# Picked tiles from TensorE in three edge passes, and norm stages that write the residual's tile in place

## The chip, the cores and the metric

The kernel runs on one core of a Trainium2 chip. The metric is the device time of one execution in microseconds (us). Before the change the median of three runs is 4959.43 us (4954.1 to 4971.25).

## What is computed

A graph of 3125 nodes with 256 features and 50000 edges goes through four layers, each added to its input and normalized per node. Layer 0 is three weighted graph convolutions, layer 1 an edge convolution with a maximum over the edges by `dst`, layer 2 an attention with 8 heads, layer 3 three edge convolutions with a maximum over the edges by `src` and a batch norm:

```python
x = _layernorm(x + L0(x, src, dst, edge_weight, ...))
x = _layernorm(x + L1(x, src, dst, ...))     # e = relu((x[dst]-x[src]) @ th.T + th_b + x[src] @ ph.T + ph_b); segment_max by dst
x = _layernorm(x + L2(x, [src, dst], ...))
x = _layernorm(x + L3(x, src, dst, ...))
# L3, three times: xi, xj = x[src], x[dst]
#   agg = segment_max(relu((xj - xi) @ thetas[l].T + xi @ phis[l].T), src);  x = relu(batch_norm(agg))
```

A term that depends only on the node over which the maximum goes (its "own term") is the same for all its edges, so it is added after the maximum.

## The kernel before

Nodes lie in 25 tiles of 128 (`NT`), the last with 53 rows. Edges are sorted and cut into 128 chains of 392 (`ET`), one chain a partition; step t of all chains is a tile of 128 edges, and four tiles are a group (`GT`), 98 groups in all (`NG`). The program is a row of stages with a barrier between them.

A node stage (`node_products`, n1 to n6) makes, tile by tile, a table row per node: the tile is staged, transposed by TensorE (`turn`, L1150), copied to `XT` by ScalarE (`ahead`, L1178), multiplied with up to two weights (`product`, L1157 and L1161); ScalarE writes the first result (`behind`, L1560) and VectorE the second (`out2`: L1581 in n4, L1900 in n5, L1914 in n6). The table goes to DRAM. In n4, n5 and n6 the layer norm comes first: VectorE adds up and takes statistics (`add_up`, L1085), `aggregate` (L1090, L1092), ScalarE takes the root (L1190), VectorE makes factor and shift and writes the normed tile to `R` (`apply`, L1098, L1100, L1104), and ScalarE writes the same into the residual `X` in place (`keep`, L1195). The steps of a stage are queued on each engine in a fixed order by `pipelined`: in turn s a step with lead k works on tile s + k. An engine runs its queue strictly in order. VectorE has `add_up` 5, `apply` 2, `aggregate` 4, `behind` 0 ahead; ScalarE `square_root` 3, `ahead` 1, `keep` 1, `behind` 0.

An edge pass (`edge_pass`) follows each table. GpSimd (POOL) issues one indirect DMA per tile of edges (L1287), which gathers the 128 rows of the table that the edges name, into six sets of four (`SETS`); it waits until the link of the group six back is done. VectorE links them (`link`, L1336): each output is a maximum (or sum) of the output before it and the gathered rows. SyncE stores each group in DRAM. e0 to e2 belong to layer 0, e3 to layer 1 (by dst; beside it VectorE and TensorE work out the order of the edges by src, L945 to L947 and L961), the attention has its own pass, and e5, e6 and e7 are layer 3, by src, through the index `BYSRC`. `own_term_beside` (L1531) hangs the own terms of a layer onto the pass: one tile per group for the first 25 groups, two matmuls (L1543) and a copy into `C` (L1551). In e6 and e7 it is there; the own terms of e3 and e5 come from n4 and n6. A batch norm (`batch_norm`) follows each pass by src: it gathers the last output of each node, adds the own term by a matmul with the identity (L1394), and keeps the transposed tiles in `YT`, from which the next table and the next own terms are made.

## Time and profile before

| | |
|---|---|
| median of the runs | 4959.43 us |
| the profiled execution | 4956.68 us, of which the span is 4954.9 |
| POOL busy | 3314.1 us (67%) |
| VectorE (DVE) busy | 3038.8 us (61%) |
| TensorE (PE) busy | 1564.2 us (32%), clock granted on the mean 0.567 |
| ScalarE (ACT) busy | 1032.1 us (21%) |
| data moved | 898.09 MB, 181 GB/s |

All times in the rows are of the one profiled execution. A row names the line of the kernel, the engine, the operation, its output and inputs by the program's tensor names (most buffers are cut from `ARENA` and `WORK`), and how many instructions it stands for. A matmul in f32 has two records, a transpose one. The clock is a share of the full 2.4 GHz.

### The profile page before, as it was taken

The numbers are of one execution on the slowest core, as the hardware profiler recorded it, in microseconds if no ns is written. First come the engines' busy times: TensorE is split into PE (matmuls) and PEld (weight loads), VectorE is DVE, ScalarE is ACT, GpSimd is POOL, SyncE is SP. The second block draws the span as 40 slices with busy tenths as digits, with TensorE's granted clock in tenths as the row PEclk, the third lists the DMA queues.
The fourth block names the chain that finished last, engine by engine and source line by source line (L and its number), as shares of the span: only waits on it lengthen the run. The fifth ranks groups of instructions, "written<-read, shape, count | busy, mean of one in ns | idle before, by whom it ended". The sixth has DMA issues, their size and how long they took to land. (4 is left out here: it accounts for less than half of the span.)

```text
span 4954.9 us, 34938 instructions
## 1 busy us (share of the span) xinstructions
PE 1564.2 (32%) x7148; PEld 1053.0 (21%) x7148; DVE 3038.8 (61%) x9035; ACT 1032.1 (21%) x2614; POOL 3314.1 (67%) x3435
## 2 busy tenths in 40 slices
PE   6221075556655566555620001400006000330004
PEld 5110053334433343222310001300005000230003
DVE  5897565566655568999868888633334333433335
ACT  3333334443344432000121111200002000110002
POOL 3777747776577755777657774177775777657774
PEclk8555575556655577555665555755558555665556
DMA  2766636665466634666447664166654666456663
GB/s 87 231 196 220 207 124 208 209 206 176 153 207 208 207 106 135 204 204 204 149 132 222 218 220 139 56 206 204 205 192 139 204 204 206 152 176 204 204 206 119
DMA packets 319655, 898.09 MB, mean 181 GB/s; under 512 B 75371, under 2 KB 111576, under 8 KB 319320
## 3 DMA queue, kind: packets, MB, share of 16 engines
q0 software_dynamic: 161760, 439.40, 31.8%
q1 hardware_dynamic: 157688, 456.53, 24.6%
q14 instruction: 151, 1.24, 0.1%
q8 instruction: 56, 0.92, 0.1%
HBM read 449.86 MB, written 445.80 MB: 181 GB/s over the span
## 5 line engine op out<-in xcount | busy, mean ns | idle before, releaser
L1287 POOL DMA_INDIRECT WORK<-table,SRCI x1568 | 1512.2, 964 | 642.0 <-issue 513.8
L1287 POOL DMA_INDIRECT WORK<-table,BYSRC x1176 | 1146.0, 974 | 561.5 <-issue 435.5
L1336 DVE SCALAR_TENSOR_TENSOR WORK<-WORK,LOWE 128x256 f32<-128x256 f32 x1564 | 763.2, 488 | 965.2 <-DMA WORK<-table,BYSRC 893.3
L1336 DVE SCALAR_TENSOR_TENSOR WORK<-WORK,NST,e_mv 128x256 f32<-128x256 f32 x1173 | 563.3, 480 | 500.0 <-ACT e_mv L1306 265.4
L1306 ACT ACTIVATE e_mv<-WORK,WE 128x256 f32<-128x256 f32 x1176 | 491.3, 463 | 837.0 <-DMA WORK<-table,SRCI 798.8
L990 PE MATMUL bn_ps<-ident,WORK 128*128 128x128 f32 x6 | 2.0, 434 | 1490.0 <-PEq L148 1490.0
L1641 POOL DMA_INDIRECT WORK<-table_attention,SRCI x392 | 373.1, 952 | 119.4 <-issue 119.1
L990 PEld LDWEIGHTS bn_ps<-ident,WORK 128*128 128x128 f32 x6 | 0.9, 202 | 1491.1 <-issue 1491.1
L1418 ACT ACTIVATE WORK<-bn_ps 128x256 f32<-128x256 f32 x3 | 1.1, 383 | 1495.2 <-PE bn_ps L1001 1495.2
L961 PE MATMUL e_hi<-ARENA 128*128 128x392 bf16 x392 | 205.4, 524 | 229.0 <-DVE ARENA L947 229.0
L897 PE MATMUL e_rb<-ARENA 98*128 98x128 bf16 x392 | 114.9, 293 | 444.5 <-ACT ARENA L913 444.5
L899 PE MATMUL e_ra<-ARENA 98*128 98x32 f32 x784 | 249.2, 412 | 0.0
L961 PE MATMUL e_lo<-ARENA 128*128 128x392 bf16 x392 | 208.0, 531 | 0.0
L899 PEld LDWEIGHTS e_ra<-ARENA 98*128 98x128 f32 x784 | 196.5, 311 | 45.7
L897 PEld LDWEIGHTS e_rb<-ARENA 98*128 98x128 bf16 x392 | 95.6, 244 | 462.7 <-ACT ARENA L913 462.7
L1766 DVE SCALAR_TENSOR_TENSOR WORK<-WORK,NST,att_g 128x256 f32<-128x256 f32 x343 | 165.0, 481 | 21.2 <-DVE att_g L1749 10.4
L1801 PE MATMUL comb<-ident,WORK 128*8 128x128 f32 x1 | 0.4, 370 | 527.5 <-PEq L148 527.5
L1144 PE MATMUL n_x<-WORK 128*128 128x256 f32 x200 | 72.6, 454 | 207.2 <-DVE WORK L1061 199.0
L887 PE MATMUL e_rt<-identb,ARENA 128*98 128x128 bf16 x392 | 132.7, 339 | 12.3 <-DVE ARENA L263 12.3
L946 DVE TENSOR_SCALAR ARENA<-iota_b,ARENA 128x128 bf16<-128x128 bf16 x392 | 129.9, 331 | 0.0
L945 DVE TENSOR_SCALAR ARENA<-iota_h,ARENA 128x392 bf16<-128x392 f16 x392 | 129.2, 330 | 0.2 <-DVEq L938 0.2
L961 PEld LDWEIGHTS e_hi<-ARENA 128*128 128x128 bf16 x392 | 54.0, 138 | 348.9 <-DVE ARENA L947 297.8
(355 smaller groups left out, 4391.0 us busy)
## 6 DMA issues: line engine op xcount, KB each, us to landing
edge_results<-WORK SPq DMA_DIRECT2D x686, 512.0 KB, 3.2
edge_results_attention<-WORK SPq DMA_DIRECT2D x98, 544.0 KB, 3.2
WORK<-table,SRCI POOLq DMA_INDIRECT x1568, 2.9
table<-ARENA SPq DMA_DIRECT2D x35, 640.0 KB, 3.2
WORK<-table,BYSRC POOLq DMA_INDIRECT x1176, 2.9
WORK<-table_attention,SRCI POOLq DMA_INDIRECT x392, 3.2
table_attention<-ARENA SPq DMA_DIRECT2D x5, 660.0 KB
X<-in_x SPq DMA_DIRECT2D x4, 640.0 KB
```

Of the source, the lines that this page charges most:

```text
L887: eng.transpose(turned_hot[0:HI, 0, n * P:(n + 1) * P], rank_hi[:, b, n, :], identb[:, :])
L897: eng.matmul(pb[:, cols], rank_t[0:HI, b, 0, cols], rank_t[0:HI, b, 0, cols], start=True, stop=False)
L899: last = eng.matmul(pa[:, n * LO:(n + 1) * LO], rank_tf[0:HI, b, cols], HIST[0:HI, ds((k + first) * RB + n, 1), :].rearrange("p o l -> p ( ...
L945: eng.tensor_scalar(oh_place[:, b, n, :], iota_h[:, :], place_hi[:, ds(t, 1)], None, ALU.is_equal)
L946: eng.tensor_scalar(oh_pay[:, b, n, 0, :], iota_b[:, :], place_lo[:, ds(t, 1)], pay_hi[:, ds(t, 1)], ALU.is_equal, ALU.mult)
L961: last = eng.matmul(sums[d][:, :], oh_pay[:, q % 2, n, d, :], oh_place[:, q % 2, n, :], start=False, stop=False)
L1144: eng.matmul(xps[:, t % 2, 0:D], SEL[:, slot, :], CARRY if crossing else ENDS, start=True, stop=True).then_inc(crossed, 1)
L1287: eng.indirect_dma_start(G[:, q * GT + k, 0:D], None, T, bass.IndirectOffsetOnAxis(ap=index[:, t:t + 1], axis=0)).then_inc(got[q].sem, 16)
L1306: last = eng.activation(bank[:, k * D:(k + 1) * D], G[:, first + k, 0:D], ACT.Copy, scale=WE[:, ds(g * GT + (2 * h + k), 1)])
L1336: eng.scalar_tensor_tensor(O[:, q % OB, k, :], behind, mask[:, ds(g * GT + k, 1)], here, op0, op1).then_inc(linked, 1)
L1641: eng.indirect_dma_start(G[:, q * GT + k, :], None, T2, bass.IndirectOffsetOnAxis(ap=SRCI[:, t:t + 1], axis=0)).then_inc(got[q].sem, 16)
L1766: eng.scalar_tensor_tensor(OA[:, i, t, 0:D], OA[:, i, t - 1, 0:D] if t else scaled_row, NST[:, ds(b * BT + t, 1)], here, ALU.mult, ALU.add ...
```

## The change

**The passes by src, e5 to e7.** In 28 of the 98 groups (`PICKS`: 0, 4, 7, 11, 14, ..., 95) POOL gathers three tiles and not four. The fourth is made on the chip: the table lies in `AGG` in SBUF too, so a matmul of one-hots with it picks the rows. VectorE writes the node numbers of the 128 edges on a diagonal (`lay_out`), TensorE spreads them over all partitions with a matmul of ones (`spread_nodes`), VectorE compares them with the numbers of the nodes, five node tiles at a time (`one_hots`), TensorE sums 25 matmuls in PSUM (`pick`), and the link reads its rows there.

**The node stages with a norm, n4 to n6.** VectorE no longer writes the normed tile to `R`. ScalarE's `keep` writes it into `X` alone, `turn` transposes it from there, and `keep` has lead 2 and stands ahead of `ahead`. In n4 and n6 the product for the own term goes away; the transposed tile stays in `C`, and `own_term_beside` makes the own terms in e3 (with the bias as a third matmul) and in e5.

**The batch norm** keeps its transposed tiles in `C` instead of `YT`, since the one-hots take the place of `YT`.

```diff
@@ node_products
-                        eng.wait_ge(kept, t + 1)
+                        if t >= u:
+                            eng.wait_ge(staged, t - u + 1)
                         eng.reciprocal(factor[:, slot:slot + 1], root[:, slot:slot + 1]).then_inc(factors, 1)
...
-                        eng.wait_ge(factors, t * 2 + 2)
-                        eng.wait_ge(turned, t + 1)
-                        eng.tensor_scalar(R[:, slot, :], tile_of(X, t), factor[:, slot:slot + 1], shift[:, slot:slot + 1],
-                                          ALU.mult, ALU.add).then_inc(staged, 1)
...
+                        here = R[:, slot, :] if norm is None else X[:, t, :]
...
+                        here = C[:, t, 0:D] if keep_turned else XT[:, slot, :]
...
-                        eng.wait_ge(staged, t + 1)
+                        eng.wait_ge(factors, t * 2 + 2)
                         eng.activation(tile_of(X, t), tile_of(X, t), ACT.Identity,
-                                       bias=shift[:, slot:slot + 1], scale=factor[:, slot:slot + 1]).then_inc(kept, 1)
+                                       bias=shift[:, slot:slot + 1], scale=factor[:, slot:slot + 1]).then_inc(staged, 1)
...
-                        pipelined(NT, u, eng, (square_root, 3), (ahead, 1), (keep, 1), (behind, 0), flat=True)
+                        pipelined(NT, u, eng, (square_root, 3), (keep, 2), (ahead, 1), (behind, 0), flat=True)
@@ edge_pass
-                        for k in range(GT):
+                        for k in range(GT - (g in pick_of)):
...
+                    def spread_nodes(i):
+                        if i < len(picks):
+                            eng.wait_ge(laid, i + 1)
+                            if i >= 2:
+                                eng.wait_ge(hots, (i - 1) * BITS)
+                            eng.matmul(rows_ps[:, i % 2, 0:P], ones[:, :], diag[:, i % 2, :], start=True, stop=True).then_inc(spread, 1)
+                    def pick(g, q, turn):
...
+                        spread_nodes(i + 1)
+                        if i >= 4:
+                            eng.wait_ge(linked, (picks[i - 4] + 1) * GT + 8)
+                        for c in range(BITS):
+                            eng.wait_ge(hots, i * BITS + c + 1)
+                            for j in range(c * CH, (c + 1) * CH):
+                                n = P if j < NT - 1 else LAST
+                                last = eng.matmul(made_ps[:, i % 4, 0:D], hot_rows[0:n, i % 2, j, :], AGG[0:n, j, :], start=j == 0, stop=j == NT - 1)
+                            last.then_inc(used, 1)
...
+                                if k == GT - 1 and g in pick_of:
+                                    eng.wait_ge(used, (pick_of[g] + 1) * BITS)
+                                    here = made_ps[:, pick_of[g] % 4, 0:D]
...
+                    def one_hots(g, q, turn):
...
+                            eng.wait_ge(spread, i + 1)
+                            for c in range(BITS):
+                                if i >= 2:
+                                    eng.wait_ge(used, (i - 2) * BITS + c + 1)
...
+                                eng.tensor_tensor(hot_rows[:, i % 2, at, :], rows_ps[:, i % 2, 0:P].unsqueeze(1).broadcast_to([P, CH, P]),
+                                                  key[:, at].unsqueeze(2).broadcast_to([P, CH, P]), ALU.is_equal).then_inc(hots, 1)
...
+                    picking = [(lay_out, 7), (one_hots, 5)] if picks else []
@@ own_term_beside
-                                last = eng.matmul(own[:, g % 2, 0:D], YT[:, k, g * P:(g + 1) * P], DF3[:, layer, k, :], start=k == 0, stop=k == 1)
+                                last = eng.matmul(own[:, g % 2, 0:D], CT[:, g, k, :], w[:, k, :], start=k == 0, stop=k == 1 and bias is None)
+                            if bias is not None:
+                                last = eng.matmul(own[:, g % 2, 0:D], ones[0:1, :], bias[0:1, :], start=False, stop=True)
@@ flow_l3
+        PICKS = [g for g in range(NG) if g * 28 // NG != (g - 1) * 28 // NG]
-                edge_pass(f"e{5 + l}", BYSRC, (ALU.add, ALU.max), LOWE, False, own_term_beside(l) if l else nothing_beside)
+                edge_pass(f"e{5 + l}", BYSRC, (ALU.add, ALU.max), LOWE, False, own_term_beside(DF3[:, l]), picks=PICKS)
```

How the queues change is shown at three places. First VectorE's at the first pass by src (e5), before; the branch opens the pass, L1336 is the link:

```order
L1914 COPY ARENA<-n_m 128x256 x3
L148 UNCONDITIONAL_BRANCH
L1315 UNCONDITIONAL_BRANCH
L1332 COPY WORK<-WORK 128x256
L1336 SCALAR_TENSOR_TENSOR WORK<-WORK,LOWE 128x256 x391
```

The same place after; L1383 is `lay_out`, L1393 `one_hots`, L1376 the link, `e_pm` a picked tile in PSUM:

```order
L1398 TENSOR_SCALAR ARENA<-iota_b,iota_p 128x25
L1383 TENSOR_SCALAR ARENA<-ident,ARENA 128x128
L1393 TENSOR_TENSOR ARENA<-e_pr,ARENA 128x640 x5
L1383 TENSOR_SCALAR ARENA<-ident,ARENA 128x128
L1393 TENSOR_TENSOR ARENA<-e_pr,ARENA 128x640 x5
L1383 TENSOR_SCALAR ARENA<-ident,ARENA 128x128
L1372 COPY WORK<-WORK 128x256
L1376 SCALAR_TENSOR_TENSOR WORK<-WORK,LOWE 128x256 x2
L1376 SCALAR_TENSOR_TENSOR WORK<-WORK,LOWE,e_pm 128x256
L1376 SCALAR_TENSOR_TENSOR WORK<-WORK,LOWE 128x256 x4
L1393 TENSOR_TENSOR ARENA<-e_pr,ARENA 128x640 x5
L1376 SCALAR_TENSOR_TENSOR WORK<-WORK,LOWE 128x256 x8
```

Two picks' comparisons now stand ahead of the first link, and later ones stand between links, five groups ahead of the link that uses them.

TensorE's queue at the second pass by src (e6), before; L1410 belongs to the batch norm, L1543 is the own term, L990 opens the next norm:

```order
L1410 MATMUL bn_ps<-TURNED,ARENA 128x256 x50
L148 UNCONDITIONAL_BRANCH
L1290 UNCONDITIONAL_BRANCH
L1543 MATMUL e_own<-TURNED,ARENA 128x256 x50
L148 UNCONDITIONAL_BRANCH
L1373 UNCONDITIONAL_BRANCH
L990 MATMUL bn_ps<-ident,WORK 128x128 x2
```

And after; L1310 is `spread_nodes`, L1325 `pick`, L1623 the own term:

```order
L1310 MATMUL e_pr<-ARENA,ones 128x128 x2
L1325 MATMUL e_pm<-ARENA 128x256 x25
L1623 MATMUL e_own<-TURNED,ARENA 128x256 x8
L1310 MATMUL e_pr<-ARENA,ones 128x128
L1325 MATMUL e_pm<-ARENA 128x256 x25
L1623 MATMUL e_own<-TURNED,ARENA 128x256 x6
```

The own terms now stand between the picks, and each spread stands ahead of the 25 matmuls of the pick before it.

ScalarE's queue in the middle of n5, one turn and the start of the next, before; L1190 is the root, L1178 `ahead`, L1195 `keep`, L1560 `behind`:

```order
L1190 ACTIVATE ROWSUMS<-ROWSUMS 128x1
L1178 ACTIVATE WORK<-n_t 128x256
L1195 ACTIVATE X<-X,ROWSUMS 128x256
L1560 ACTIVATE ARENA<-n_m 128x256
L1190 ACTIVATE ROWSUMS<-ROWSUMS 128x1
```

And after (L1189, L1194 `keep`, L1177 `ahead`, L1642 `behind`):

```order
L1189 ACTIVATE ROWSUMS<-ROWSUMS 128x1
L1194 ACTIVATE X<-X,ROWSUMS 128x256
L1177 ACTIVATE WORK<-n_t 128x256
L1642 ACTIVATE ARENA<-n_m 128x256
L1189 ACTIVATE ROWSUMS<-ROWSUMS 128x1
```

`keep` has moved ahead of `ahead`, and by its lead it now works on the tile whose factors VectorE makes in the same turn.

## Rows read from the trace of the kernel before

**Rows 1.** The page's busy time of each engine, us, share of span, instructions.

```profile
PE 1564.2 (32%) x7148; PEld 1053.0 (21%) x7148; DVE 3038.8 (61%) x9035; ACT 1032.1 (21%) x2614; POOL 3314.1 (67%) x3435
```

**Rows 2.** Stretches: us, PE, PEld, DVE, ACT, POOL busy (x), PEclk, DMA share, GB/s.

```profile
1911.09:2414.01 502.92, 269.79 (x778) 99.80 (x778) 462.17 (x1568) 0.00 (x0) 383.80 (x392) 0.51 0.63 203
3198.65:3699.30 500.65, 0.00 (x0) 0.00 (x0) 189.09 (x388) 0.00 (x0) 381.55 (x392) 0.50 0.63 203
3708.14:3714.90 6.76, 5.46 (x17) 3.92 (x18) 3.10 (x11) 0.53 (x2) 4.72 (x5) 0.50 0.28 79
3714.90:3745.80 30.90, 30.79 (x231) 28.93 (x229) 20.16 (x51) 8.77 (x24) 18.94 (x20) 0.99 0.31 90
```

**Rows 3.** Groups of instructions in the first pass by src: busy, mean ns | idle.

```profile
L1287 POOL DMA_INDIRECT WORK<-table,BYSRC x392 | 381.5, 973 | 241.2 <-PEq L148 122.1 <-issue 117.9 <-DVE WORK L1336 1.2
L1336 DVE SCALAR_TENSOR_TENSOR WORK<-WORK,LOWE 128x256 f32<-128x256 f32 x387 | 188.8, 488 | 304.7 <-DMA WORK<-table,BYSRC 294.3
```

**Rows 4.** Order of time in the first pass by src: start, duration, [idle before].

```profile
3405.19 0.95 POOL L1287 DMA_INDIRECT WORK<-table,BYSRC  x1 [0.30 <-issue]
3405.24 2.05 DVE L1336 SCALAR_TENSOR_TENSOR WORK<-WORK,LOWE 128x256 f32<-128x256 f32 x4 [3.34 <-DMA WORK<-table,BYSRC]
```

**Rows 5.** Groups of instructions at the start of the second pass by src.

```profile
L1543 PE MATMUL e_own<-TURNED,ARENA 128*128 128x256 f32 x100 | 23.5, 401 | 4.2 <-PEq L148 4.2
```

**Rows 6.** Order of time, TensorE, at the start of n4 and inside n6.

```profile
1845.08 0.69 PE L1150 MATMUL n_t<-ident,WORK 128*128 128x128 f32 x2 [1.26 <-DVE WORK L1104]
1845.56 1.92 PE L1157 MATMUL n_m<-TURNED,WORK 128*128 128x256 f32 x4
1847.27 1.47 PE L1161 MATMUL n_m<-TURNED,WORK 128*128 128x256 f32 x4
...
3162.04 1.03 PE L1157 MATMUL n_m<-TURNED,WORK 128*128 128x256 f32 x4
3162.90 1.03 PE L1161 MATMUL n_m<-TURNED,WORK 128*128 128x256 f32 x4
```

**Rows 7.** Groups of VectorE instructions by form, whole execution.

```profile
L1749 DVE TENSOR_TENSOR att_g<-WORK,att_p 128x512 f32<-128x512 f32 x196 | 125.2, 684 | 0.0
...
L1903 DVE TENSOR_TENSOR ARENA<-ARENA 128x256 f32<-128x256 f32 x25 | 10.6, 425 | 0.9
```

**Rows 8.** Order of time, VectorE, one turn of n5.

```profile
2475.72 0.17 DVE L1900 COPY ARENA<-n_m 128x16 f32<-128x16 f32 x1
...
2477.54 0.43 DVE L1085 BATCH_NORM_STATS2 BS<-X 128x6 f32<-128x256 f32 x1
...
2478.07 0.21 DVE L1100 TENSOR_SCALAR ROWSUMS<-MV,ROWSUMS 128x1 f32<-128x1 f32 x1
2478.32 0.41 DVE L1104 TENSOR_SCALAR WORK<-X,ROWSUMS 128x256 f32<-128x256 f32 x1
...
2478.93 0.17 DVE L1900 COPY ARENA<-n_m 128x16 f32<-128x16 f32 x1
```

**Rows 9.** Order of time, ScalarE, the same turn of n5.

```profile
2476.05 0.38 ACT L1178 ACTIVATE WORK<-n_t 128x256 f32<-128x256 f32 x1
2476.33 0.59 ACT L1195 ACTIVATE X<-X,ROWSUMS 128x256 f32<-128x256 f32 x1
2477.37 0.38 ACT L1560 ACTIVATE ARENA<-n_m 128x256 f32<-128x256 f32 x1 [0.45 <-PE n_m L1161]
```

**Rows 10.** Order of time, ScalarE, in the last norm.

```profile
4928.21 2.57 ACT L1437 ACTIVATE X<-X,ROWSUMS 128x256 f32<-128x256 f32 x5 [3.74 <-DVEq L1506]
```

**Rows 11.** VectorE's last step of turns 0 and 20, in n4 and n6.

```profile
1849.30 0.42 DVE L1581 TENSOR_TENSOR ARENA<-n_m,B 128x256 f32<-128x256 f32 x1 [2.05 <-ACT ARENA L1560]
...
1898.53 0.42 DVE L1581 TENSOR_TENSOR ARENA<-n_m,B 128x256 f32<-128x256 f32 x1 [0.96 <-ACT ARENA L1560]
...
3142.80 0.42 DVE L1914 COPY ARENA<-n_m 128x256 f32<-128x256 f32 x1 [2.78 <-ACT ARENA L1560]
...
3186.01 0.42 DVE L1914 COPY ARENA<-n_m 128x256 f32<-128x256 f32 x1 [0.88 <-ACT ARENA L1560]
```

More of the change, by code:

```diff
@@ L1247, in nothing_beside, with edge_pass, dmas @@
             return {}
-        def edge_pass(name, index, ops, mask, weighted, beside=nothing_beside):
+        def edge_pass(name, index, ops, mask, weighted, beside=nothing_beside, picks=()):
             op0, op1 = ops
             U = 2 * SETS
+            pick_of = {g: i for i, g in enumerate(picks)}
+            CH, BITS = 5, NT // 5
+            hot_rows, diag, node_of, key = carve(YBASE, ((2, NT, P), F32), ((2, P), F32), ((NG,), F32), ((NT,), F32))
+            def dmas(g):
+                return sum(GT - (k in pick_of) for k in range(g % SETS, g + 1, SETS))
             with Stage(nc, name) as st:
```

93 lines of the change are left out of this document (62 added, 31 removed).

## The prediction

> **What bounds the kernel now.** I read the page's busy line first. No engine is near full: GpSimd (POOL) 67%, VectorE 61%, TensorE 32% [rows 1]. An average over stages says little, so next came the table by stage. A stage called a pass holds 98 groups of four gathers on POOL: 392 gathers take 502.92 us in the pass beside which the edges are ordered and 500.65 in the first pass by src [rows 2]; the other two by src look like it. The reader is to see that these spans hardly depend on what the other engines do: VectorE is busy for 462 us in one and for 189 in another, and POOL's busy time reads 383.80 and 381.55.
>
> Then the groups of instructions of one pass by src: POOL's 392 gathers have a mean of 973 ns, and their idle time inside the pass is 117.9 us "issue", against 1.2 us of waiting for VectorE; VectorE's running maximum (488 ns each) has 294.3 us of waiting for gathered data [rows 3]. In the order of time a gather is 0.95 us with 0.30 before it [rows 4]. So POOL's own rate, 500.65 / 392 = 1.277 us per gather, is the bound of a pass by src; VectorE needs 2.05 us per group of four [rows 4] where a group takes 5.1.
>
> **The change: the three passes by src.** POOL issues 364 gathers and not 392. The 28 that go are worth 28 x 1.277 = 35.8 us a pass, 107.3 us in three, if nothing else becomes later than POOL. One of the three engines that take the work over at a time:
>
> VectorE, per picked tile: one 128x128 product with the identity and five comparisons of 128x640. No row has that comparison. Below it lies the 128x256 form at 425 ns, beside it the 128x512 form with one operand in PSUM at 684 [rows 7]; the slope between them is 1.01 ns a column, so 0.81 us, with 0.68 and 1.1 as ends. Five are 4.1 us (3.4 to 5.5). The layout, of 128 columns, is under the 0.43 of the 256-column form; 4.5 in all. A pick comes every 3.5 groups, that is every 465 / 28 = 16.6 us. In this time the links take 3.5 x 2.05 = 7.2 us, so 11.7 of 16.6. A single group with comparisons in it is late by some 1.5 us (4.1 + 2.05 against 4.7), but POOL waits only for the link six groups back, six times 4.75 us.
>
> TensorE, per picked tile: one matmul of 128 columns and 25 of 256 in f32. The own terms of the second pass by src were 50 such matmuls (100 records) in 23.5 us, so 0.47 each [rows 5]; 25 are 11.75 us. At the low clock two of them are 1847.27 - 1845.56 = 1.71 us [rows 6], so 25 are 21.4. The link with the picked tile waits for all 25. They can begin once the layout of the pick after them is through, three to four groups ahead (14 to 19 us). At the high clock they are done in 12, so the link is on time. A burst that begins at the low clock: behind the first pass by src the first 6.76 us show 0.50 (1.2 GHz) over nearly dense matmuls, and the 30.9 us behind them 0.99 (2.4 GHz) [rows 2]. Such a pick costs about 3.4 us more, 15.1. That is still under 16.6, and lateness of a few us goes into the six groups. In the first 25 groups the own terms add 3.5 x 0.94 = 3.3 us a pick on TensorE; then it hardly pauses at all, and what it lacks again goes into POOL's distance.
>
> At this place a rule of the Trainium skill speaks against the change. The row first: over the pass where the edges are ordered, in which TensorE is busy 270 us of 503 in turns with VectorE, the granted clock is 0.51, the 1.2 GHz level [rows 2]. By "TensorE: Matmul & The Clock Gate", section "HAM oscillation — how this bites in real kernels", a loop whose bursts of matmuls are parted by waits starts every burst at the low clock. By that rule every pick would be the 15.1 us kind, still under the 16.6 that POOL gives it; it takes nothing from the sum and is the best case for the third rival below.
>
> So I take -107 us for the passes. Ends: 0 (cover gone, the pass as long as before) and 364 x 1.283, the rate of the pass with VectorE busiest [rows 2], which would give back 2 us a pass. At a pass's start two sets of comparisons (9 us) stand ahead of the first link, which has to wait for the first gathers anyway; I estimate the first pick 6 to 10 us late (5 us of layout and comparisons and 12 of matmuls, against 5.1 for the first four gathers and their landing), within POOL's distance. The bias by a third matmul and the own terms beside the pass by dst: 2.6 us a group at the low clock beside 270 / 98 = 2.8 for the eight there, where a group takes 5.1; nothing waits for it within a group. I cost it at nothing; if it did not hide, 25 groups x 0.3 us would be 7.
>
> **The change: stages with a norm (n4, n5, n6).** VectorE loses a write of 128x256 per tile, 0.41 us [rows 8]. But ScalarE's `keep` now needs the factors of the same turn, and stands ahead of `ahead` and `behind`; VectorE's last step of a turn waits for `behind`. A loop comes up. For n5: copy to end of shift, 2475.72 to 2478.28, is 2.56 us [rows 8]; then `keep` starts 0.04 later (the gap between the shift's end and the write that waits for it now), the next activation 0.495 behind it (five in a row take 2.57, one 0.59 [rows 9, 10]), `ahead` to the next 0.28, `behind` 0.38 [rows 9], and 0.04 back. That is 3.80 against 2478.93 - 2475.72 = 3.21 now, with VectorE then the one that waits. Over 19 turns +11 us. Ends: 0 if the engines slip a turn against each other in a way I don't see, +15 if `keep` doesn't overlap.
>
> n6 has only the statistics: 2477.54 to 2478.28 = 0.74, and the same 1.24 for ScalarE and the hand-overs, so 1.98 us. Now 43.21 us over 20 turns, 2.16 [rows 11], which is TensorE's: its two products, of two matmuls of 256 columns each, are 1.72 (twice 3162.90 - 3162.04 [rows 6]), and the transposes come on top. After, one product less; at the low clock the one left is 1.71 and the two transposes 1845.56 - 1845.08 = 0.48, so 2.19 [rows 6]. Between 1.98 and 2.19: I take 2.1, -1 us, and -3 for the filling and draining of the stage, where TensorE was alone late. n4 is n6 plus the bias add, 0.43 to 0.57: 2.4 to 2.5 a turn against 49.23 / 20 = 2.46 [rows 11]: even in the middle, and -2 where the stage fills and drains. Sum of the three: +11 - 4 - 2 = +5, ends -8 and +15.
>
> **Batch norms.** The same operations from other addresses; the 128x640 activations read rows with gaps. I take 0.
>
> **Sum.** 4956.68 of the profiled execution (span 4954.9) - 107 + 5 = 4854.7. The profiled execution lies 2.75 us below the median of the runs, 4959.43; so a median of 4857.
>
> **Rivals.** First, TensorE as the bound, slower: if the clock stays low all through a pass by src, as it did in the ordering pass [rows 2], each pick takes 21.4 us and its first matmul, 21.6, and 28 of them with the own terms (25 x 1.7) are 647 us against 501, so +146 a pass, +440 us: about 5300. The point from which it decides is 501 / 28 = 17.9 us a pick for even, 16.6 for a full gain. Against it: an engine that takes 21.6 us a pick has no pauses left, and behind the pass, where it worked nearly without one, it ran at 0.50 for 6.76 us and then at 0.99 [rows 2].
>
> Second, VectorE holding up POOL, slower: were no gather able to run during the 28 x 4.1 us of comparisons, a pass would be 465 + 115 = 580, +79 each, so about 5200. Even is at 36 us of it a pass. Against it: with VectorE busy 462 of 503 us, and not 189 of 501, POOL's gathers took 383.80 and not 381.55 us [rows 2]. The Trainium skill, "SBUF — State Buffer", section "SBUF: two separate sides", in what it calls the "DVE blocks DMA" trap, says that some VectorE operations shut GpSimd out of a port it needs for writing descriptors. By that rule the layout, f32 from SBUF to SBUF, could be such a one; that would be 28 times 0.43 us or less, 12 us a pass.
>
> Third, a part is lost: the picks come late in bursts, a few us of POOL waiting per pick in the first 25 groups or a third of the gain elsewhere: 15 to 35 us given back, about 4885. For it: the chain VectorE, TensorE, VectorE, TensorE of each pick has four hand-overs and only two buffers of one-hots.
>
> Fourth, the gathers that stay get longer, because data and not issue set the rate: no gain, 4962. Against it: POOL's idle time names only issue, and the DMA share is 0.63 [rows 2].
>
> **Chances.** The forecast 83%, the third 8%, the fourth 2%, TensorE's clock 3%, VectorE and POOL 2%, and 2% for something else of either sign. The forecast's own spread is from the norm stages (-8 to +15) and the pass's rate: 4842 to 4872. The range reaches to the third rival: 4842 to 4893. A measurement of this kernel tells 0.3%, 15 us, from no change; the likeliest case lies 100 us off. Faster 0.93, within 0.3% 0.02, slower 0.05.
>
> **What would show it.** In the changed profile: 364 gathers per pass by src in 465 us at 1.28 each, with no more than a few us of waiting for VectorE; comparisons near 0.81 us; 25 matmuls in 11 to 15 us per pick; a TensorE clock that is up for most of a pass; turns of 3.8 us in n5 with VectorE waiting for ScalarE's copy, 2.5 in n4 and 2.0 to 2.1 in n6. Wrong would be: POOL waiting for the running maximum over 10 us a pass, TensorE busy without a gap to the pass's end, or n5 as long as before.

## The result and the profile after

The changed kernel takes 4841.63 us (median of 8 runs, 4836.32 to 4847.54) beside 4958.76 for the kernel before: ratio 0.9764, 95% interval 0.9753 to 0.9774. The forecast, 4857, had the sign and most of the mechanism; the time fell just below the range (4842 to 4893). The profiled spans are 4838.0 and 4954.9 us, so 116.9 us went.

The page's busy line of the changed kernel:

```profile
PE 2613.1 (54%) x11566; PEld 1927.3 (40%) x11566; DVE 3309.1 (68%) x9420; ACT 1042.5 (22%) x2664; POOL 3227.1 (67%) x3351
```

Against [rows 1] TensorE and VectorE do 1050 and 270 us more, POOL 87 less, and the kernel is shorter: what POOL sheds counts.

The three passes by src of the changed kernel, from the first gather to the end of the last (columns as in [rows 2]):

```profile
3202.14:3665.68 463.54, 368.78 (x1556) 305.81 (x1556) 294.77 (x555) 9.60 (x25) 352.95 (x364) 0.90 0.65 212
3745.66:4207.33 461.67, 368.45 (x1556) 305.50 (x1556) 293.73 (x555) 9.60 (x25) 351.10 (x364) 0.90 0.65 213
4288.08:4749.61 461.53, 369.92 (x1556) 306.65 (x1556) 294.45 (x556) 9.60 (x25) 350.94 (x364) 0.89 0.65 213
```

They were 500.65 [rows 2], 501.57 and 501.11 us; 116.6 us went here. The groups of the first of them, and who POOL waited for (the wait view: in total, times, longest):

```profile
L1299 POOL DMA_INDIRECT WORK<-table,BYSRC x364 | 353.0, 970 | 224.3 <-issue 212.7 <-DVE WORK L1376 11.6
L1325 PE MATMUL e_pm<-ARENA 128*128 128x256 f32 (+1 forms) x1400 | 335.6, 401 | 0.0
L1393 DVE TENSOR_TENSOR ARENA<-e_pr,ARENA 128x640 f32<-128x640 f32 x140 | 104.8, 816 | 5.1 <-PE e_pr L1310 5.1
L1383 DVE TENSOR_SCALAR ARENA<-ident,ARENA 128x128 f32<-128x128 f32 x27 | 8.0, 298 | 0.0
POOL WORK L1299 <- DVE WORK L1376: 11.6, 38, 0.3
```

The last row is to be read with its longest wait: 38 times 0.3 us is the gap that every gather has, so POOL never waited for VectorE before a gather. (That it is held up inside some gathers is shown below.) The answering row of [rows 3] has a mean of 973 ns for 392 gathers.

One turn of VectorE in n5, and ScalarE beside it, which answer to [rows 8, 9]:

```profile
2477.55 0.17 DVE L1981 COPY ARENA<-n_m 128x16 f32<-128x16 f32 x1 [0.93 <-ACT ARENA L1642]
2479.89 0.21 DVE L1101 TENSOR_SCALAR ROWSUMS<-MV,ROWSUMS 128x1 f32<-128x1 f32 x1
...
2481.32 0.17 DVE L1981 COPY ARENA<-n_m 128x16 f32<-128x16 f32 x1 [0.93 <-ACT ARENA L1642]
...
2480.14 0.60 ACT L1194 ACTIVATE X<-X,ROWSUMS 128x256 f32<-128x256 f32 x1 [2.54 <-DVE ROWSUMS L1101]
2480.65 0.36 ACT L1177 ACTIVATE WORK<-n_t 128x256 f32<-128x256 f32 x1
2480.91 0.37 ACT L1642 ACTIVATE ARENA<-n_m 128x256 f32<-128x256 f32 x1
```

The loop can be walked: copy 2477.55, shift ends 2480.10, normalizing write 2480.14, the two copies, the next copy 2481.32. The turn is 3.77 us.

Where the 116.9 us went, from the starts and ends of POOL's stretches in both traces:

| stretch | before to after, us | forecast |
|---|---|---|
| stages before n4 and n4 | -0.3, -0.4 | 0, -2 |
| pass with the edge ordering (own terms beside) | +1.0 | 0 |
| n5 | +11.1 | +11 |
| the attention's combine, n6 | -2.6, -5.3 | 0, -4 |
| three passes by src | -37.1 -39.9 -39.6 = -116.6 | -107.3 |
| last gather of such a pass to first gather of the norm | -4.6 (9.5 to 8.0 each) | 0 |
| norms | +0.7 | 0 |

### The profile page after: what moved, and what is told of

It is laid out like the page before. It is cut to its first block and busy times, and to the rows that moved or that the text cites. A ratio compares the mean times of both kernels' runs of the same rounds, so it can differ in the third digit from the quotient of the medians.

```text
span 4838.0 us, 44346 instructions
## 1 busy us (share of the span) xinstructions
PE 2613.1 (54%) x11566; PEld 1927.3 (40%) x11566; DVE 3309.1 (68%) x9420; ACT 1042.5 (22%) x2664; POOL 3227.1 (67%) x3351
## 3 DMA queue, kind: packets, MB, share of 16 engines
q8 instruction: 91, 1.49, 0.1%
## 5 line engine op out<-in xcount | busy, mean ns | idle before, releaser
L1299 POOL DMA_INDIRECT WORK<-table,BYSRC x1092 | 1055.0, 966 | 528.1 <-issue 492.2
L1376 DVE SCALAR_TENSOR_TENSOR WORK<-WORK,LOWE 128x256 f32<-128x256 f32 x1480 | 720.9, 487 | 474.8 <-DMA WORK<-table,BYSRC 399.8
L1325 PE MATMUL e_pm<-ARENA 128*128 128x256 f32 (+1 forms) x4200 | 1007.6, 401 | 0.0
L1376 DVE SCALAR_TENSOR_TENSOR WORK<-WORK,NST,e_mv 128x256 f32<-128x256 f32 x1173 | 563.2, 480 | 500.2 <-ACT e_mv L1343 264.0
L1325 PEld LDWEIGHTS e_pm<-ARENA 128*128 128x128 f32 (+1 forms) x4200 | 837.2, 203 | 149.5 <-issue 28.5
L1393 DVE TENSOR_TENSOR ARENA<-e_pr,ARENA 128x640 f32<-128x640 f32 x420 | 314.5, 816 | 16.5 <-PE e_pr L1310 16.5
L961 PE MATMUL e_hi<-ARENA 128*128 128x392 bf16 x392 | 179.5, 458 | 219.3 <-DVE ARENA L947 219.3
L961 PE MATMUL e_lo<-ARENA 128*128 128x392 bf16 x392 | 182.3, 465 | 0.0
L1310 PE MATMUL e_pr<-ARENA,ones 128*128 128x128 f32 x168 | 48.6, 380 | 239.9 <-DVE ARENA L1383 239.9
```

The costliest lines, as they stand in the source:

```text
L961: last = eng.matmul(sums[d][:, :], oh_pay[:, q % 2, n, d, :], oh_place[:, q % 2, n, :], start=False, stop=False)
L1299: eng.indirect_dma_start(G[:, q * GT + k, 0:D], None, T, bass.IndirectOffsetOnAxis(ap=index[:, t:t + 1], axis=0)).then_inc(got[q].sem, 16)
L1310: eng.matmul(rows_ps[:, i % 2, 0:P], ones[:, :], diag[:, i % 2, :], start=True, stop=True).then_inc(spread, 1)
L1325: last = eng.matmul(made_ps[:, i % 4, 0:D], hot_rows[0:n, i % 2, j, :], AGG[0:n, j, :], start=j == 0, stop=j == NT - 1)
L1376: eng.scalar_tensor_tensor(O[:, q % OB, k, :], behind, mask[:, ds(g * GT + k, 1)], here, op0, op1).then_inc(linked, 1)
L1393: eng.tensor_tensor(hot_rows[:, i % 2, at, :], rows_ps[:, i % 2, 0:P].unsqueeze(1).broadcast_to([P, CH, P]), key[:, at].unsqueeze(2).broad ...
```

## Experiments

All ratios are to the kernel before. "The floor" is the length of most gathers, 0.947 us with 0.303 between them; "above the floor" is the sum of what the gathers of a pass have over it: 10.9 to 11.8 us before, 8.8, 7.0 and 6.7 after. The "end" of a pass is the time from its last gather to POOL's first gather in the batch norm behind it.

### Which half gives the time: no picks, and half of them

```diff
-        PICKS = [g for g in range(NG) if g * 28 // NG != (g - 1) * 28 // NG]
+        PICKS = []
```

> Asks which half of the change the 117 us come from, and to which half two small gains belong that the forecast had not: the gathers that stay in a pass by src became shorter (9 us in three passes), and the stretch from the last gather of such a pass to the first gather of the batch norm behind it shrank from 9.5 to 8.0 us (4.6 us in three). The kernel is the changed one with an empty list of picked tiles: 392 gathers in each pass by src, the node stages and the two own terms as in the changed kernel. Theory (all of it comes with the picks): the time is that of the kernel before plus what the node stages cost up to the first gather by src, 3.5 us: 4962, ratio 1.0007; passes by src of 500.6 to 501.6 us, ends of 9.5. Rival (the layout of the node stages and of the batch norm gives the small gains): passes of 497.5 to 498.5 and ends of 8.0, so 4949, ratio 0.998.

> The changed kernel with 14 picked tiles in a pass by src and not 28. Asks whether what a picked tile saves is the same for each. Theory (every pick saves a gather, and the long gathers, one in eight before, grow rarer with every group whose turn is shifted by a pick): half of the gain, passes of 482 to 483.5 us (501.1 less 14 x 1.277 is 483.2), total 4900 to 4903. Rival (the long gathers go because VectorE's comparisons run at all, so that the gain of 9.3 comes whole with the first picks): passes of 480 us, total 4894. Rival (the saving is more than a gather by a fixed part of each pick, 0.11 us): 481.7.

Without picks 4960.97 us, ratio 1.0002 (0.9993 to 1.0012); passes of 500.9 to 501.6, ends of 9.52 to 9.53. All of the gain comes with the picks, and so do two smaller parts of it that the forecast had not: shorter gathers and shorter ends. The node stages together cost next to nothing. With 14: 4902.58 us, 0.9891 (0.9874 to 0.9907); passes of 482.58, 483.87 and 483.51, 11.0 us above the floor on average. So the first 14 gathers save 17.8 us, 1.27 each, as the theory had it, and the next 14 save 21.1: the extra gain is neither a fixed part of each pick nor there from the first pick. The ends fell to 8.4 to 8.5.

### Why gathers are longer than the floor

When VectorE's last running maximum of a group ends, the store of the group can go. POOL and VectorE over two groups of the first pass by src, kernel before:

```profile
3461.63 0.95 POOL L1287 DMA_INDIRECT WORK<-table,BYSRC  x1 [0.30 <-issue]
3462.89 1.11 POOL L1287 DMA_INDIRECT WORK<-table,BYSRC  x1 [0.30 <-issue]
...
3468.10 0.95 POOL L1287 DMA_INDIRECT WORK<-table,BYSRC  x1 [0.30 <-issue]
3461.65 2.05 DVE L1336 SCALAR_TENSOR_TENSOR WORK<-WORK,LOWE 128x256 f32<-128x256 f32 x4 [3.31 <-DMA WORK<-table,BYSRC]
3466.49 2.07 DVE L1336 SCALAR_TENSOR_TENSOR WORK<-WORK,LOWE 128x256 f32<-128x256 f32 x4 [2.79 <-DMA WORK<-table,BYSRC]
```

The maxima end at 3463.70 and 3468.56: 0.81 us into the gather of 3462.89, which takes 1.11, and 0.46 into that of 3468.10, which takes 0.95. Over the three passes of the kernel without picks, in all 113 groups whose last maximum ended 0.8 to 0.9 us after a gather's start this gather took over 1.05 us, and in none of the 112 where it ended 0.45 to 0.5 after one. Two things happen together there, the end of a maximum and the issue of a store. One run, of the kernel without picks, took something else from each pass:

```diff
+                        if name == "e5":          # no store
+                            eng.sem_inc(stored[q % OB], 16)
+                            return
...
+                            if name == "e6" and k < GT - 1:   # one maximum of four
+                                eng.sem_inc(linked, 1)
+                                continue
+                            if name == "e7" and k == 0:       # 0.45 us later
+                                eng.tensor_copy(diag[:, 0:2, :], behind.rearrange("p (k n) -> p k n", k=2))
```

> Asks why gathers are longer than 0.947 us at all. With no picks a pass by src holds 392 gathers with 11.3 to 11.9 us above 0.947 each, some 50 of them over 1.05 us, nearly all the last gather of every second group, in which VectorE's running maximum ends and the store of the group is issued. The kernel is the changed one without picks, and takes one thing from each pass by src: the first does not store its results, the second leaves out three of the four running maxima of each group (one of 0.49 us stays in place of 2.05), the third has a copy of 128x256 more ahead of the four, so that each maximum and each store comes 0.45 us later (the output is not the reference's). Theory (the issue of the store and the gather get into each other's way): first pass 392 x 1.25 = 490 us with next to nothing above the floor, second 501, third 490 to 501. Rival (VectorE's reads and writes do it): first 501, second 492 or less, third 503. Rival (data in flight, that is the DMA engines' load): first 495, the others 501.

The three passes of that kernel, POOL's busy time and count:

```profile
3205.76:3695.87 490.11, 371.00 (x392) 0.52 0.36 105
3776.29:4267.66 491.37, 372.27 (x392) 0.52 0.62 208
4349.19:4851.00 501.81, 382.70 (x392) 0.52 0.62 203
```

Without stores one gather of 392 is over 1.05 us, and 0.4 us stand above the floor. That does not yet show that the store holds the gather up, since the maxima moved too: without stores the gathered rows arrive sooner, a group's maxima start 1.9 us behind its fourth gather (1.8 to 1.95 in most groups) where they started 2.3 to 2.9 behind it, and the last one ends 1.0 to 1.2 us into a gather in 94 of 98 groups, an instant at which no gather was long in the kernel without picks either. With the stores kept, but ending after one maximum, 1.7 us; 56 of 97 of these maxima end at the same harmless instants. The delayed pass kept its 12.0 us; its maxima ended at other instants, many again at bad ones.

The last kernel of this question stored two groups at once (on 36 picks; see below):

> As free_36, and in the passes by src one store for two groups (1 MB) in place of one for each. In the traces a gather was over 1.05 us long where the last running maximum of a group, after which the store is issued, ended 0.2 to 0.35, 0.75 to 0.9 or over 1.3 us after the gather's start, and never where it ended 0.4 to 0.7 or 1.0 to 1.2 after it; a pass without stores had one such gather in place of 50. Theory (the issue of a store lengthens the gather it meets at that instant): half of the stores, so half of the 9 us a pass above the floor are gone, 3 x 4.5 = 13 us, less about 1.5 us a pass as the last store has twice the data: 4755. Rival (what costs is the data of the store, not its issue): the gathers stay as they are and the end is later, 4770.

It took 4763.99 us (0.9604, 0.9590 to 0.9617), no faster than its partner with single stores (4753.7, 0.9587, 0.9572 to 0.9603). The sum above the floor stayed at 8.7 us (8.3 with single stores) and the ends grew from 8.7 to 9.3. Half the stores did as much harm, so the theory that the issue of a store costs fell. The trace of this kernel also shows what does cost. A maximum and a gather in its second pass by src, and a maximum that reads a picked tile in PSUM (`e_pm`) and a gather in its third:

```profile
3789.89 0.48 DVE L1390 SCALAR_TENSOR_TENSOR WORK<-WORK,LOWE 128x256 f32<-128x256 f32 x1
3790.02 1.18 POOL L1313 DMA_INDIRECT WORK<-table,BYSRC  x1 [0.30 <-issue]
...
4446.55 0.48 DVE L1390 SCALAR_TENSOR_TENSOR WORK<-WORK,LOWE,e_pm 128x256 f32<-128x256 f32 x1
4446.71 0.95 POOL L1313 DMA_INDIRECT WORK<-table,BYSRC  x1 [0.30 <-issue]
```

The stores next to the first pair are issued at 3783.64 and 3792.63, so none is near it. The maximum ends 0.35 us into the gather, and the gather takes 1.18 us, until 0.83 behind that end. The second maximum ends 0.32 us into its gather, but one of its inputs lies in PSUM, and the gather keeps its 0.95.

All 45 passes by src of the 15 traces, 16659 gathers, fit this. In 2714 gathers a VectorE instruction with all its tensors in SBUF, a maximum in 2655 cases, had begun over 0.06 us before the gather and ended 0.14 to 0.44 us into it: each of these gathers took 0.946 us or until 0.82 us behind the end of that instruction, whichever was longer, to within 0.02 us. In 1381 a comparison or a picked link, with one operand in PSUM, did so: none was over 0.96 us. Of the other 12564, 15 were. So it is VectorE's work within SBUF that holds a gather up. It need not be the last maximum of a group: in the example before, the third ends at 3463.18, 0.29 us into the gather that takes 1.11. From the instants of the maxima alone the three passes before come out at 10.9, 11.8 and 11.2 us above the floor (10.9, 11.8 and 11.3 measured), and those after at 8.7, 6.9 and 6.7 (8.8, 7.0 and 6.7). So far as these sums show, the stores matter only in that they shift the maxima. How VectorE's work holds POOL up is not shown.

### Work added, nothing removed

```diff
-                        for k in range(GT - (g in pick_of)):
+                        for k in range(GT - (g in pick_of and not all_gathered)):
...
+                          picks=([0], [95], PICKS)[l], all_gathered=l == 2)
```

> The changed kernel with other picks: one in the first pass by src (group 0), one in the second (group 95), and in the third all 28 are worked out on VectorE and TensorE but their tiles are gathered as well and the gathered ones used: the work is added and nothing removed. Asks two things. First, whether picking costs POOL anything. Theory: no; the third pass holds 392 gathers in 500 to 502 us as before, with no wait for VectorE, less up to 4 us if the shifted instants of the stores make the long gathers rarer. Rival (the 28 x 1.25 us were partly paid back by slower gathers): 504 or more. Second, why the stretch behind the last gather of a pass was 9.53 us in every pass without picks, whenever its last running maximum ended, and with picks 3.12 us behind that maximum. Theory (it is the count or the spacing of POOL's gathers): one pick is enough, 8.0 to 8.8 in the first two passes, 9.53 in the third. Rival (TensorE or VectorE at work near the end of the pass): 9.53, 8.0 to 8.8, 8.0 to 8.8. Total: 4960 less 1.25 a pass in two, 4955 to 4958.

4958.94 us, 1.0003 (0.9992 to 1.0015). Its passes:

```profile
3204.58:3705.49 500.91, 382.04 (x391) 0.53 0.63 203
3786.44:4286.62 500.18, 381.31 (x391) 0.54 0.63 203
4366.91:4865.38 498.47, 379.28 (x392) 0.88 0.63 204
```

The third pass does all the comparisons and matmuls of 28 picks, still gathers 392 tiles, and is 1.7 to 3.1 us shorter than the passes without picks: above the floor stand 8.2 us and not 11.3, since the comparisons push the maxima to other instants. That is the larger part of the 3.8 us a pass (11.3 to 7.5) by which the sum above the floor fell in the changed kernel. It also shows that the comparisons and matmuls of the picks cost POOL nothing, which was the second rival.

The ends were 9.62, 9.53 and 9.63, so neither one missing gather nor the added work shortens them. A run for that alone:

```diff
+                          picks=(PICKS[:7], PICKS[-7:], PICKS[:14])[l])
```

> The changed kernel with seven picks in the first 25 groups of the first pass by src, seven in the last 25 groups of the second, and fourteen in the first half of the third. With no or one pick the batch norm's first gather came 9.53 to 9.63 us behind the last gather of the pass; with 14 or more spread over the pass 7.9 to 8.9, that is a fixed distance behind the last running maximum. Theory A (it is the number of gathers issued so far): 9.53 with seven in either place, or 8.4 in both; fourteen give 8.4. Rival B (it is what stands in the pass near its end, so TensorE and VectorE busy and POOL's groups of three): 9.53, 8.4, 9.53. Passes by the model of 1.25 us a pick and unchanged long gathers: 492.3, 492.3, 483.6.

4928.12 us in its one timed run (one pair of runs, no interval); ends of 9.29, 9.05 and 8.64, passes of 492.26, 491.22 and 482.79. The end shrinks as more gathers are missing, wherever they are missing, until the last maximum and its store set it: in every kernel with 14 or more picks spread over the pass (and one store a group) the norm's first gather comes 3.9 us behind the last maximum, and TensorE's first matmul there 3.12, which is 0.50 us behind the landing of the last store. In the full passes the last store had landed 1.2 to 1.8 us before that matmul, and in the pass without stores the end was 9.53 us as well, so the store is not what holds a full pass up. The data of the last gather had all been moved by 2.4 us behind its end, so they are not it either. What is late there stays open, 4.6 us.

### The point from which TensorE decides

> The changed kernel with 33 picked tiles in a pass by src: the same eight in the first 28 groups (where TensorE also has the own terms), and 25 in the 70 groups behind, one in 2.8 groups. Asks what bounds the passes next. A pick has now 455/33 = 13.8 us, on average 13.0 in the dense part. TensorE's matmuls of one pick took 11.15 us at the high clock, the two for spreading 0.38, and 3 to 7 us more where a pick was interrupted by a low clock. Theory (with less idle time the clock stays up, and POOL stays the bound): 5 x 1.268 = 6.3 us less a pass, 19 in three, total 4822.5, ratio to before 0.9725. Rival (the low stretches of the clock stay as they are, 13.2 us a pick on average): TensorE is the bound in the dense part, 25 x 13.2 = 330 us against 325 at POOL's rate, so 5 us of each pass are lost and nothing is gained: 4838 to 4842. Rival (TensorE falls behind and starts each pick late and cold): slower than the changed kernel, 4860.

4826.52 us, 0.9733 (0.9717 to 0.9749). Its passes were 456.55, 457.05 and 456.01 us, 5.7 shorter than with 28, the theory's 6.3 less 0.6. (The profiled execution is longer than the median by 9 us; in it the attention's combine ran at the low clock, below.) Forty picks, on the best kernel:

> As the kernel ahead of it, with 40 picks, 32 of them in the last 70 groups: a pick every 2.19 groups, 9.8 us at POOL's rate, where TensorE needs 11.15 + 0.38 = 11.53 at the high clock. Asks for the point from which TensorE decides, which the forecast's rival put at one pick's time on TensorE. Theory (TensorE is the bound of the dense part): 32 x 11.53 = 369 us for it against 28 x 11.4 = 320 in the kernel with 36 picks, so POOL waits for the running maximum some 40 to 50 us a pass and the passes take 495 to 505: 4765 + 3 x 46 = 4900. Rival (POOL still decides): passes of 449, 4750.

4855.18 us, 0.9782 (0.9768 to 0.9797), slower than 36 picks (4753.70, below) by 101 us, where some 140 were expected. A stretch of its first pass as a whole and by group, and one of POOL's waits:

```profile
3300.00:3620.00 320.00, 320.00 (x1460) 268.12 (x1459) 229.38 (x419) 0.00 (x0) 228.61 (x234) 1.00 0.60 199
L1333 PE MATMUL e_pm<-ARENA 128*128 128x256 f32 (+1 forms) x1404 | 313.3, 381 | 0.0
L1307 POOL DMA_INDIRECT WORK<-table,BYSRC x234 | 229.2, 980 | 91.4 <-issue 62.5 <-DVE WORK L1384 29.0
L1401 DVE TENSOR_TENSOR ARENA<-e_pr,ARENA 128x640 f32<-128x640 f32 x140 | 105.0, 817 | 70.3 <-PE e_pr L1318 70.3
3490.59 1.17 POOL L1307 DMA_INDIRECT WORK<-table,BYSRC  x1 [2.15 <-DVE WORK L1384]
```

TensorE has no pause in these 320 us, at the granted clock of 1.00; VectorE waits for it and POOL for VectorE, mostly 2.1 to 2.7 us at a time. A pass takes 473 to 474 us and its end 17.6, 29 us in all more than with 36 picks: TensorE starts with a lead of some picks, so POOL waits only from 285 to 300 us into the pass on. The first rival of the forecast names the right engine; the point lies between 36 and 40 picks, at 11.4 us a pick.

### The loop in n5, and the same loop in n4 and n6

```diff
-                        pipelined(NT, u, eng, (square_root, 3), (keep, 2), (ahead, 1), (behind, 0), flat=True)
+                        pipelined(NT, u, eng, (square_root, 3), (ahead, 1), (behind, 0), (keep, 2), flat=True)
```

> The changed kernel with ScalarE's turn in the three node stages with a norm in another order: square root, the copy of the turned tile, the copy of the product, and the normalizing write last, where the changed kernel has the normalizing write second. Asks whether the loop that the forecast worked out for n5 (VectorE's factors, ScalarE's normalizing write, its two copies, VectorE's last step of the turn) is what made n5 11 us longer. Theory (it is that loop): nothing that VectorE waits for stands behind the factors any more; n5's turn falls from 3.77 to VectorE's own work, about 3.21 less 0.41 = 2.8 us, so n5 loses 19 x 0.97 = 18 us, n4's turn falls from 2.66 to TensorE's 2.2 to 2.4 (5 to 9 us), n6's stays at 2.09: total 4841.6 - 25 = 4817. Rival (ScalarE itself or the hand-overs to TensorE set the turn): as before in order, 4840. Rival (TensorE gets its tile a turn later and then waits): n6 longer, 4845.

4891.51 us, 0.9863 (0.9847 to 0.9879), 50 us slower than the changed kernel. n5 did as expected: a turn of 2.77 us and 16.0 us less from its first scatter to its last. But n4 took 23 us more and the attention's combine and n6 together 44 more (10 of it the combine, by TensorE's clock, see below); the turns in n4 and n6 went to 3.46. In n6:

```profile
3212.57 0.69 PE L1148 MATMUL n_t<-ident,X 128*128 128x128 f32 x2 [1.07 <-ACT X L1194]
3213.05 1.91 PE L1156 MATMUL n_m<-TURNED,ARENA 128*128 128x256 f32 x4
3215.10 0.38 ACT L1642 ACTIVATE ARENA<-n_m 128x256 f32<-128x256 f32 x1 [1.43 <-PE n_m L1156]
3215.38 0.59 ACT L1194 ACTIVATE X<-X,ROWSUMS 128x256 f32<-128x256 f32 x1
3216.03 0.69 PE L1148 MATMUL n_t<-ident,X 128*128 128x128 f32 x2 [1.07 <-ACT X L1194]
```

A second loop has formed: product, its copy, the normalizing write behind it, the transposes that need this write, the product again: 3216.03 - 3212.57 = 3.46. TensorE pauses in each round and runs at the low clock (a product is 1.91 us, 1.03 to 1.13 at the high one), which makes the loop longer still. In n5 VectorE's 2.77 us hide it.

So n5 alone got the new order (with 33 and with 36 picks), and in n4 and n6 VectorE's last step, which there only passes on that ScalarE's copy is done, was taken out; those who waited for it wait for the copy:

```diff
+                        late = name == "n5"
+                        pipelined(NT, u, eng, (square_root, 3), *[(keep, 2)] * (not late), (ahead, 1), (behind, 0),
+                                  *[(keep, 2)] * late, flat=True)
...
+                alone = out2 is nothing_else
+                if alone:
+                    done = moved
...
-                        pipelined(NT, u, eng, *selecting, (add_up, 5), (apply, 2), (aggregate, 4), (behind, 0), flat=True)
+                        pipelined(NT, u, eng, *selecting, (add_up, 5), (apply, 2), (aggregate, 4), *[(behind, 0)] * (not alone), flat=True)
```

> The kernel with 33 picks, and in n5 alone ScalarE's normalizing write at the end of its turn; n4 and n6 as in the changed kernel. In the kernel with that order in all three stages n5's turn was 2.76 us and not 3.77, but n4's went up and n6's to 3.46, where TensorE at the low clock (product 1.91 us) stands in a loop with ScalarE's last two writes. Theory (the loops are independent of each other): n5 loses 16 us against 33 picks alone, 4826.5 - 16 = 4810, ratio 0.970. Rival (n5's gain comes back behind it, where the attention pass waits for something else, or TensorE starts the combine at the low clock, 12 us): 4822.

> As the kernel before in this call, with 36 picks in a pass by src, 28 of them in the last 70 groups, one in 2.5 groups or 11.4 us at POOL's rate of 1.27 a gather. TensorE needs 11.15 + 0.38 = 11.5 us a pick at the high clock. Theory (TensorE is even with POOL; without pauses the clock stays up): 28 x 11.55 = 323 us for the dense part against 320 at POOL's rate, so a pass takes 3 x 1.25 less 3 = about 1 us less, 4807 to 4810. Rival (a late pick makes everything wait and the clock falls again): 28 x 12.5 = 350, +30 a pass, 4900. Rival (no bound is near): 4810 - 11 = 4799.

> As the kernel with 33 picks and n5's order changed, and in n4 and n6 VectorE no longer ends its turn by waiting for ScalarE's copy of the product: whoever waited for VectorE's word waits for the copy itself. In these two stages that last step does nothing else. Asks whether the loop factors, normalizing write, two copies, VectorE's last step set the turn in n4 (2.66 us where the forecast had 2.4 to 2.5) and in n6 (2.09). Theory (it did): VectorE works ahead; n4's turn falls to ScalarE's or TensorE's own 1.9 to 2.2, n6's to 1.85 as in the last turns of the stage now; 20 x 0.5 + 20 x 0.2 = 14 us less: 4796. Rival (TensorE at the low clock sets both: transposes 0.48 and product 0.86 to 1.71, then waits for the copy): n4 2.2 and n6 2.09, 4801. Rival (nothing changes since ScalarE's own chain sets the turn): 4810.

> The best kernel so far (33 picks, n5's normalizing write last, n4 and n6 without VectorE's last step; 4772.4) with 36 picks, 28 of them in the last 70 groups. With 33 and 36 picks and nothing else different the passes took 455.6 and 453.8 us. Theory (POOL's issue is the bound up to here): 3 x 1.8 to 3 x 3.8 us less, 4761 to 4767, ratio 0.961. Rival (at 36 TensorE has become the bound in the dense part): 4772.

| kernel | median, us | ratio (95% interval) |
|---|---|---|
| 33 picks, n5 changed | 4813.53 | 0.9709 (0.9696 to 0.9722) |
| 36 picks, n5 changed | 4802.59 | 0.9686 (0.9673 to 0.9699) |
| 33 picks, n5 changed, n4 and n6 free | 4772.38 | 0.9625 (0.9612 to 0.9638) |
| 36 picks, n5 changed, n4 and n6 free | 4753.70 | 0.9587 (0.9572 to 0.9603) |

The last is the best version here, 88 us below the changed kernel. Its range over five runs is wide, 4751 to 4770 us; of the 19 us between the last two medians the passes by src, 9 us shorter in the profiled executions, explain half. n5's new order gave 13 us in the medians and 8.5 in the stage itself (profiled executions), where 16 were expected. The 41 us of the free n4 and n6 were three times my estimate. In n4 of the changed kernel, and then of the free one:

```profile
1863.53 0.43 DVE L1663 TENSOR_TENSOR X<-X,MB 128x256 f32<-128x256 f32 x1 [1.08 <-ACT ARENA L1642]
1864.62 0.21 DVE L1101 TENSOR_SCALAR ROWSUMS<-MV,ROWSUMS 128x1 f32<-128x1 f32 x1
1864.87 0.60 ACT L1194 ACTIVATE X<-X,ROWSUMS 128x256 f32<-128x256 f32 x1 [1.43 <-DVE ROWSUMS L1101]
1865.64 0.37 ACT L1642 ACTIVATE ARENA<-n_m 128x256 f32<-128x256 f32 x1
1866.19 0.43 DVE L1663 TENSOR_TENSOR X<-X,MB 128x256 f32<-128x256 f32 x1 [1.07 <-ACT ARENA L1642]
```

```profile
1862.89 0.41 DVE L1671 TENSOR_TENSOR X<-X,MB 128x256 f32<-128x256 f32 x1
1864.39 0.41 DVE L1671 TENSOR_TENSOR X<-X,MB 128x256 f32<-128x256 f32 x1
1863.66 1.13 PE L1160 MATMUL n_m<-TURNED,ARENA 128*128 128x256 f32 x4
1865.15 1.12 PE L1160 MATMUL n_m<-TURNED,ARENA 128*128 128x256 f32 x4
```

The turn fell from 2.66 to 1.49 us, in which the profile shows no wait of VectorE (busy for 1.27 us of it) or of TensorE (1.39), and in n6 from 2.09 to 1.2 to 1.36. The loop had been the whole bound. My estimate took the low clock for TensorE's floor in the free turn; its products already took 1.12 to 1.13 us in the changed kernel, so that this floor was never there.

## Why the prediction was right, and where it failed

**The range and the passes.** The step that failed is the passes' term, "28 x 1.277 = 35.8 us a pass": it measured 37.1, 39.9 and 39.6, 116.6 and not 107.3 in all. 1.277 is a mean over two kinds of gather. A gather that goes takes the floor with it, 1.250 us, 35.0 a pass; the other 2.1 to 4.9 us are gathers that stay and are held up by a running maximum less often. The ends of this term were no gain and a slower rate; for a faster one I had named no mechanism, though 1.277 beside the order of time's 0.95 + 0.30 [rows 4] showed that something was left. What was left is VectorE's doing. The prediction read from [rows 2] (383.80 us of gathers beside 462 us of VectorE, 381.55 beside 189) that VectorE hardly bears on POOL; but 13.0 and 10.7 us of these two sums stand above 392 gathers of 0.946, and in the passes by src it is the instants of the maxima that put them there, not how long VectorE is busy. The second part that the sum had at nothing is the end of a pass, -4.6 us. Its cause is open. The two are 13.9 of the 15 us between forecast and result.

**The cover.** VectorE's comparisons were estimated at 0.81 us; they took 0.816 each and 3.74 in a row of five. A pick on TensorE was put at 12 to 15 us:

```profile
3407.44 11.15 PE L1325 MATMUL e_pm<-ARENA 128*128 128x256 f32 x50
3424.86 0.80 PE L1310 MATMUL e_pr<-ARENA,ones 128*128 128x128 f32 x2 [6.28 <-DVE ARENA L1383]
3425.45 12.35 PE L1325 MATMUL e_pm<-ARENA 128*128 128x256 f32 x50
```

11.15 us at the high clock, and 12.35 where the burst came after a pause of 6.28 us. Of the 84 picks 45 took 11.15 to 11.25 us and 39 took 12.3 to 13.8, 12.00 in the mean. The granted clock was 0.90 in the mean of a pass, far from the 0.51 of the first rival. By the Trainium skill, "TensorE: Matmul & The Clock Gate", section "HAM oscillation — how this bites in real kernels", bursts parted by waits start low; the trace agrees for these 39 and not for some others that also came after a wait, and the price was 0.85 us a pick in the mean and not the rival's 10.

**Low odds for the right reason.** The third rival (a part given back) did not come: no gap between two gathers was over 0.31 us in a pass by src. The fourth is refuted by every kernel with fewer gathers. The second, as priced by the comparisons, is refuted by the third pass of the run with work added only; VectorE does hold POOL up, but with the maxima: nearly all of the 10.9 to 11.8 us a pass above the floor before and of the 6.7 to 8.8 after. The Trainium skill's "DVE blocks DMA" trap ("SBUF — State Buffer", section "SBUF: two separate sides") would have let the 28 layouts cost up to 12 us a pass; that pass holds them all and became shorter. In kind the trace agrees with it: work of VectorE within SBUF stretches a gather to 0.82 us behind its own end. But a layout takes 0.28 us and did so to 52 gathers in all kernels together, by some 0.05 us each; the maxima, which the prediction took for harmless, did it to 2655. That it is this port is not shown.

**Norm stages.** n5: +11 forecast, +11.1 measured (8.0, 9.7 and 9.7 in three other kernels with the same stage, so the agreement to 0.1 us is chance), a turn of 3.80 forecast and 3.77 measured. n6: a turn of 2.1 and 2.09; the stage -5.3 where -4 stood. n4: -2 forecast, -0.4 measured. Its turn is 2.66 and not 2.4 to 2.5, because the hand-over from ScalarE's copy back to VectorE was put at 0.04 us and is 0.18 (1865.64 + 0.37 to 1866.19). For n6 I gave TensorE's low clock a part (2.19 as the upper end); it was the same loop as n4's, as its free turn of 1.2 to 1.36 shows.

**Not forecast, and not of the change.** The first part of the attention's combine, with the same instructions on TensorE, took 21.74 us before and 19.13 after, and in other kernels up to 30.68. These stretches run from POOL's first gather to VectorE's last selection, before, after, and with 33 picks:

```profile
3044.89:3066.63 21.74, 19.42 (x90) 16.97 (x90) 14.06 (x59) 11.71 (x43) 16.56 (x18) 0.73 0.39 105
3056.27:3075.40 19.13, 16.81 (x89) 14.90 (x90) 14.02 (x59) 11.69 (x43) 14.55 (x16) 0.83 0.39 104
3055.52:3086.20 30.68, 28.37 (x87) 23.86 (x88) 13.54 (x59) 11.68 (x43) 23.37 (x25) 0.50 0.38 105
```

The granted clock (third from the end) goes with the time. TensorE is busy for nearly all of the stretch in each of them. So two executions can lie up to 12 us apart by this stretch alone, whatever the change; what sets the clock in it is not shown.

## What to carry to other kernels

Take work from the engine whose issue rate is the bound, and price what goes by the duration of an undisturbed instruction, not by a mean; what the mean has on top belongs to collisions with another engine, and these change when anything shifts their instants. When an experiment takes something away, check what else moved: the run without stores had no long gathers because it had shifted the maxima. Before a stage is reordered, write down every loop through the engines' queues, with the hand-overs, and look for a step that waits only to pass a word on: taking that one out of n4 and n6 gave 41 us, where moving the normalizing write had cost n5 11. An order that frees one stage can close another loop in the next, so it is chosen stage by stage.

## What the runs showed of the hardware

- A gather of 0.946 us on POOL lasts until 0.82 us behind the end of a VectorE instruction within SBUF (f32) that began over 0.06 us before it and ends 0.14 to 0.44 us into it, so up to 1.23 us (2714 of 2714 gathers, to within 0.02 us). Where the instruction has an operand in PSUM, none of 1381 gathers was over 0.96.
- A 512 KB store per group delays the arrival of gathered rows: the maxima start 2.3 to 2.9 us behind the fourth gather of a group with the stores, 1.8 to 1.95 without.
- The end of a pass is 9.5 to 9.6 us behind the last gather with 391 and 392 gathers, with stores or without, 9.0 to 9.3 with 385 and 8.4 to 8.6 with 378; with fewer, or 378 spread over the pass, it lies 3.9 us behind the last maximum.
- One TensorE loop with pauses ran 3.46 us a round at the low clock (granted 0.50), where the same stage without the loop took 1.2 to 1.36 at the high one.
